# One-hot compares against 16-bit iota rows in a four-layer graph network

### What does this kernel compute?

```python
x = _layernorm(x + _L0_gnn_ref(...))   # attention over the edges: scores, segment softmax, weighted sum
x = _layernorm(x + _L1_gnn_ref(...))   # 2 hops: h = 0.5 * segment_sum(norm * h[src], dst) + 0.5 * x; relu(h) @ W.T + b
x = _layernorm(x + _L2_gnn_ref(...))   # segment_sum(x[src] * eweight, dst) / deg, concatenated with x, @ W.T + b
x = _layernorm(x + _L3_gnn_ref(...))   # 3 hops:
...
        deg = segment_sum(ones_like(src), src, n)     # out-degree
        norm = clip(deg, 1.0, None)[:, None] ** (-0.5)
        result = feature @ W + b
        h = feature
        for i in range(1, 4):
            h = segment_sum((h * norm)[src], dst, n) * norm
            result = result + (h @ W + b)
        return relu(result)
```

### Which lines change?

A 128-wide fp16 copy of the iota row (`iota_h`) is made once, and the 400-wide key row (`key_iota`) is kept in fp16 in half the bytes. The values (up to 400) are whole numbers that fp16 holds exactly. The 128-wide and 32-wide compares of histogram and build read `iota_h`; the one-hots for the destinations (`make_onehot`, fp32 output) are as before. The outputs of the touched compares are bf16 in both versions.

```diff
-        key_iota = w_qkv_t[:, 2 * NT:2 * NT + SC]
+        key_iota = w_qkv_t[:, 2 * NT:2 * NT + SC // 2].bitcast(F16)
+        iota_h = w_qkv_t[:, 2 * NT + SC // 2:2 * NT + SC // 2 + P // 2].bitcast(F16)
...
                         for t in range(TG):
-                            nc.vector.tensor_scalar(oh_hi[:, k, t, :], iota_f[:, 0:32], src_hi[:, bass.ds(g * TG + t, 1)], None, ALU.is_equal)
-                            last = nc.vector.tensor_scalar(oh_lo[:, k, t, :], iota_f[:, :], src_lo[:, bass.ds(g * TG + t, 1)], None,
+                            nc.vector.tensor_scalar(oh_hi[:, k, t, :], iota_h[:, 0:32], src_hi[:, bass.ds(g * TG + t, 1)], None, ALU.is_equal)
+                            last = nc.vector.tensor_scalar(oh_lo[:, k, t, :], iota_h, src_lo[:, bass.ds(g * TG + t, 1)], None,
                                                            ALU.is_equal)
...
-                            V.tensor_scalar(oh_src[:, j * ST + t, :], iota_f[:, :], src_lo[:, bass.ds(tile0[j] + t, 1)], None, ALU.is_equal)
+                            V.tensor_scalar(oh_src[:, j * ST + t, :], iota_h, src_lo[:, bass.ds(tile0[j] + t, 1)], None, ALU.is_equal)
                     dve.wait_ge(key_done, s + 1)
                     for t in range(2 * ST):
                         last = V.tensor_scalar(oh_key[:, t, :], key_iota, key_tile[:, k, t:t + 1], None, ALU.is_equal)
...
+                        V.tensor_copy(iota_h, iota_f[:, :])
                         link(V.tensor_scalar(key_iota[:, 0:P], iota_f[:, :], 1.0, None, ALU.add))
```

### Where does the old version spend its time?

One profiled execution on the slowest core, in us unless ns is written; L12 is line 12 of the kernel. 1 busy time (PEld: TensorE's weight loads), 2 busy tenths in 40 slices (PEclk: granted clock), 3 DMA queues, 4 the chain that ended last, 5 costly groups with the idle time before them and its releaser, 6 DMA issues.

```text
span 3235.8 us, 64248 instructions
## 1 busy us (share of the span) xinstructions
PE 2428.2 (75%) x17807; PEld 1889.7 (58%) x17807; DVE 1981.0 (61%) x6068; ACT 820.1 (25%) x1911; POOL 1707.2 (53%) x1779
## 2 busy tenths in 40 slices
PE   7788888887456656566676665767667899999996
PEld 5444544544456555455555544555555588888875
DVE  3488888886655555567788776788888411111222
ACT  3467766775000000001111110111111311111110
POOL 0577666661677777677777757777777000000000
PEclk9899999997786787788888887888888799999998
DMA  6798877882333333334444433443433222332221
GB/s 205 228 274 254 241 238 232 240 235 67 90 110 110 110 109 110 91 108 126 120 127 127 126 100 96 123 121 119 121 109 110 76 98 100 102 101 93 87 93 62
DMA packets 186024, 435.93 MB, mean 135 GB/s; under 512 B 43251, under 2 KB 89705, under 8 KB 185961
## 3 DMA queue, kind: packets, MB, share of 16 engines
q0 software_dynamic: 93184, 272.74, 28.8%
q1 hardware_dynamic: 89178, 159.17, 15.3%
q10 hardware_dynamic: 3600, 3.28, 0.3%
HBM read 390.51 MB, written 44.51 MB: 134 GB/s over the span
## 4 chain that ended last, share of the span: by engine, by line
PE 35%; issue 20%; POOL 17%; DVE 13%; DMA 6%; ACT 4%; DVEq 4%; SPq 2%; POOLq 0%; ACTq 0%
PE banks L1462 18%; POOL gath L787 17%; DVE gath L2003 3%; PE banks L1305 3%; DMA gath<-h_table,idx_slot 3%; PE banks L1364 2%; PE banks L1352 2%; DVE onehot L1793 2%; PE banks L1209 2%; DVE gath L2000 2%; PE banks L1288 1%; PE banks L1239 1%; DVEq L1991 1%; ACT onehot L880 1%; PE banks L1126 1%
## 5 line engine op out<-in xcount | busy, mean ns | idle before, releaser
L787 POOL DMA_INDIRECT gath<-h_table,idx_slot x1248 | 1250.2, 1002 | 371.4 <-issue 344.6
L1305 PE MATMUL banks<-onehot,gath 128*128 128x128 f32 x4992 | 775.7, 324 | 349.4 <-DMA gath<-h_table,idx_slot 321.1
L1305 PEld LDWEIGHTS banks<-onehot,gath 128*128 128x128 f32 x4992 | 744.7, 236 | 396.8 <-DMA gath<-h_table,idx_slot 313.1
L1462 PE MATMUL banks<-gath,misc 128*128 128x256 bf16 x1875 | 515.9, 275 | 0.0
L1462 PE MATMUL banks<-acc,misc 128*128 128x256 bf16 x2500 | 420.3, 276 | 21.9 <-DMA misc<-counts 12.7
L1364 PE MATMUL banks<-gath 128*128 128x400 bf16 x832 | 216.6, 419 | 237.2 <-DVE gath L2003 237.0
L990 ACT ACTIVATE misc<-banks 128x400 f32 x208 | 93.4, 501 | 841.6 <-PE banks L1364 841.6
L2003 DVE TENSOR_SCALAR gath<-w_qkv 128x400 bf16<-128x400 f32 x832 | 292.2, 421 | 0.0
L1364 PEld LDWEIGHTS banks<-gath 128*128 128x128 bf16 x832 | 90.1, 116 | 342.7 <-DVE gath L2003 266.5
L1462 PEld LDWEIGHTS banks<-acc,misc 128*128 128x128 bf16 x2500 | 243.0, 98 | 68.6 <-issue 15.5
L785 POOL DMA_INDIRECT rh<-kv_table,idx_slot x208 | 215.5, 1036 | 100.1 <-issue 54.1
(11 more groups left out here) (225 smaller groups left out, 3237.4 us busy)
## 6 DMA issues: line engine op xcount, KB each, us to landing
misc<-counts SPq DMA_DIRECT2D x75, 800.0 KB, 4.3
counts<-misc SPq DMA_DIRECT2D x26, 800.0 KB
gath<-h_table,idx_slot POOLq DMA_INDIRECT x1248
rh<-in_dst_rows SPq DMA_DIRECT2D x106, 128.0 KB
w_qkv<-in_ef_t SPq DMA_DIRECT2D x106, 128.0 KB
q_win<-q_table SPq DMA_DIRECT2D x210, 64.0 KB
rh<-mask_dram SPq DMA_DIRECT2D x424, 8.0 KB
kv_table<-onehot SPq DMA_DIRECT2D x25, 256.0 KB, 2.2
```

The lines of the kernel that those rows point to most:

```text
L787: pool.indirect_dma_start(row_slot[:, k, t, :], None, source, row_index).then_inc(gath_done[k][t // HALF], 16)
L1305: last = nc.tensor.matmul(banks[:, 3 * k + c, 0:P], row_slot[:, k, t, c * P:(c + 1) * P], onehot[:, k, t, :], start=(t == 0), stop=(t == T ...
L1462: last = nc.tensor.matmul(banks[:, slot, 0:D], c_slot[:, slot, c, :], parts[n % 2][j][:, c, :], start=(c == 0 and j == 0), stop=(c == NB - ...
```

### How fast was the old version?

| what | value |
|---|---|
| device time, median of 3 | 3248.29 us |
| profiled execution, span | 3235.8 us |
| busy: TensorE matmul, VectorE, ScalarE, GpSimd | 2428.2, 1981.0, 820.1, 1707.2 us |
| GCN1 pass (histogram), roughly | 800 to 1364 us |
| GCN2 pass (counts build), roughly | 1364 to 1948 us |
| SAGE pass (counts build), roughly | 1948 to 2527 us |
| dense hops | from 2527 us to the end |

### What did the forecast say?

The prediction took GpSimd's row gathers to bound the building passes: 3248 us less 20 for shorter gather stalls and 2 for the drains, rounded back to 3228 us, with 3203 to 3248 us 8 times in 10.

### Faster or slower?

The kernel now needs 0.92% more time.

The changed kernel took 3278.54 us (median of 4 runs, 3275.28 to 3287.13); the kernel before took 3247.59 us in runs beside it. The ratio is 1.0092, interval 1.0073 to 1.0112: slower by 0.9%, outside the range of the prediction and on the other side. The profiled execution's span went from 3235.8 to 3278.1 us, by 42.3 us.

What follows compares the result with a forecast made beforehand.

Steps and rivals of the forecast that it cites:

- Gathers set the pace in the building passes, and what VectorE saves turns into idle time: In the two count-building passes GpSimd's row gathers set the pace, so most of VectorE's saving becomes idle time.
- 16-bit rows double the rate of the compares, saving about 115 us in the build: Building passes: sixteen compares fall from 4.4 to about 3.3 us a group, some 115 us of VectorE work over 104 groups.
- The gathers are lengthened by runs of compares; they are the way by which the change reaches the end: Building passes: savings reach the end through gathers' length, whose excess of 0.05 us times 832 gathers is about 41 us.
- A stalled gather waits for the end of the run, so a run a third shorter has half the cost: 20 us back: Building passes: 400-wide compare runs shrink from 2.79 to about 1.95 us, halving the gathers' excess: 20 us back.
- The strongest way to the other side: faster compares hold more tightly what the gathers need, 3260 us: Gathers' excess beside 16-bit compares rises by a third, kernel 3260 us; slower by over 0.2% was given 0.07.
- The histogram pass saves VectorE time only, about 20 us: Histogram pass: about 20 us less VectorE work, in a pass that gathers pace too.
- The drains at the ends of the two building passes get about 1 us shorter each: Ends of both building passes: last group's sums queue behind a strip waiting for compares; about 1 us saved each.

### Why was the prediction wrong?

VectorE works in strips: eight 128-wide compares for the one-hot of the sources (the source run), and right behind them eight 400-wide compares for the one-hot of the key (the key run). The measured cause: the change makes the kernel 0.9% slower because more of GpSimd's row gathers are shut out by VectorE's runs of eight key compares, and in the two passes that build the counts these gathers set the pace. Gathers over 1.2 us rose from 18 to 69 of 832, and all gathers' time over 0.95 us from 59.5 to 102.8 us. By pass that is 28.2 us more in GCN2 and 15.1 us more in SAGE, and the passes grew by 28.7 and 14.2 us; the whole span grew by 42.3 us. The part that did it is the 16-bit iota of the source compares that run right ahead of the key compares, and not the key row: with the key row put back to fp32 the kernel was 1.7% slower than before, with only the key row in 16 bits 0.8% faster.

- *Gathers set the pace in the building passes, and what VectorE saves turns into idle time.* Right. VectorE's busy time fell by 126.1 us and the kernel became slower. TensorE's wait for the key compares fell from 237.0 to 22.7 us, and its wait for gathered rows rose from 118.3 to 340.9 us: one wait was traded for another, as the rows came no sooner. On the chain of work that ended last the gathers' share went from 17% to 28% of the span.

- *16-bit rows double the rate of the compares, saving about 115 us in the build.* Right: 109.8 us (85.0 of the key compares, 24.8 of the source compares). Start to start (medians inside the runs) a key compare takes 233 ns for 338, and a source compare 163 for 196. That is 0.26 ns a column for 0.52, over about 130 ns that stay. The Trainium skill, page "VectorE: DVE Perf Modes", section "Side-by-side: where the cycles go for N=2048 bf16", has modes of two and of four elements a cycle over two ports, the latter for 16-bit data, at 0.96 GHz; by my estimate from these figures an element takes 0.52 and 0.26 ns. The trace agrees.

- *The gathers are lengthened by runs of compares; they are the way by which the change reaches the end.* Right, and it decided the outcome. With a short VectorE instruction put in the middle of each key run the longest gather fell from 2.80 to 1.97 us and the kernel took 3213 us, 25 us less than the kernel before beside it (3238). With source and key compares alternating, the same sixteen instructions in another order, it took 3190 us and no gather was over 1.25 us.

- *A stalled gather waits for the end of the run, so a run a third shorter has half the cost: 20 us back.* This step failed. It took the chance that a run holds a gather to depend on the run's length alone. The price of one long gather did fall, from about 2.1 to 1.4 us over 0.95, but their number went up by 3.8 times. For the key row taken by itself the step holds: with only the key row in 16 bits the kernel took 3216 us for 3238, 21.9 us back. With the source and histogram rows in 16 bits and the key row in fp32 it took 3292 us, 53.8 us lost. So the number of held gathers hangs on the source run ahead of the key run. The prediction treated the source compares as mere VectorE time and never asked what a faster one does to the run behind it.

- *The strongest way to the other side: faster compares hold more tightly what the gathers need, 3260 us.* The right side, priced too low and given too small a chance (0.07 for slower). It had the excess rise by a third; it rose by 73%. It too named no source run: faster key compares by themselves were a gain.

- *The histogram pass saves VectorE time only, about 20 us.* Right: its two compares fell by 25.7 us (233.8 to 208.1), that pass ended 2.9 us earlier, and its share of the change was harmless. With 16-bit key row and histogram but fp32 source compares the kernel took 3217 us, 15 us less than before; with the histogram in fp32 as well, 3216 us, 22 us less.

- *The drains at the ends of the two building passes get about 1 us shorter each.* Missed, and small: from the last gather of GCN2 to the first of SAGE it was 29.4 us before and 31.0 us after, and from SAGE's last gather to its last strip product 6.9 and 8.5 us. Each is from one execution.

Why a faster source run matters was settled only as far as this: it is what stands immediately ahead of the key run. With a short reduction between source run and key run, which puts the key run off by some 0.13 us, the changed kernel took 3197 us with 17 long gathers; with the same instruction ahead of both runs it took 3265 us with 57, though the key run started as late (the kernel before took 3232 us beside both). A copy of the fp32 row beside the 16-bit rows gave 3217 us, so the place isn't it. Nor is it a shift of the gathers: of those that started 0.25 to 0.10 us ahead of the key run, 21 of 22 were held in the changed kernel and 0 of 19 before. One idea is that the key run takes over a hold from the source run. This speaks for it: in the changed kernel 45 of the 51 key runs behind a source run of about 1.38 to 1.40 us held a gather, and 24 of the 53 behind a longer one, while with the pause between the runs it was 3 of 52 and 14 of 52. But no record shows the hold itself, and it can't be all: with the pause between them 16 of the 17 held gathers started inside the key run. It stays open, as it does why the histogram's short compares in the GCN1 pass, 32 and 128 wide with 16-bit inputs, never hold a gather (the longest of that pass took 1.12 us in the changed kernel), and why alternating compares don't.

The Trainium skill, page "SBUF — State Buffer", section "Who interferes with whom", says that VectorE's two-port modes and GpSimd share one pair of ports, that the first to issue gets it whole, and that the other blocks. By that rule a DMA whose descriptors GpSimd makes should stall beside compares in these modes, and the traces agree: two gathers beside key runs took 2.27 and 2.49 us for the usual 0.95. Who comes first decides less simply here: the first of these two gathers had started 0.20 us ahead of the key run and was held all the same. That page has the pair held for one instruction; here gathers waited over several of them, up to 2.7 us behind compares of about 0.3 to 0.4 us each, so for this case the measurement decides and the unit to reason with is the run.

### What carries over to other kernels?

Where GpSimd issues gathers that set the pace, count its long instructions before touching VectorE, and look at what runs in each of them: a mean of 1.01 us hid 18 gathers of up to 3.65 us. A faster VectorE instruction can cost more than it saves when it stands right ahead of such a run: here the faster source compares saved 24.8 us of VectorE's time, and with them and the histogram's in 16 bits, and the key row in fp32, the kernel took 53.8 us more. Try to break such runs, by alternating them with another kind of instruction or by one short reduction between them: alternating made this kernel 1.5% faster than it was before the change, with no instruction more.

### What did the runs show of the hardware that was not expected?

- A gather held by a run of VectorE key compares is held to the end of the run, over up to seven borders between instructions, and ends either about 0.12 us or about 0.82 us after it. So ended all 69 long gathers of the changed kernel and 16 of the 18 of the kernel before (the other two ended 1.54 us ahead of the run's end). The Trainium skill, page "SBUF — State Buffer", section "A bandwidth-pool intuition that's wrong (but worth ruling out)", states "blocked until DVE-end + ~115 ns"; the traces agree for the gathers held near their end (0.12 us), with the end of the run in place of that of one instruction.
- It is one or the other. A key run in 16 bits that holds a gather takes 1.94 to 1.96 us in the changed kernel; one that lets gathers pass mostly takes 1.96 to 2.2 us. VectorE pays up to 0.27 us in one case, GpSimd 0.6 to 1.85 us in the other.
- One reduction of 0.21 us that moves the key run by 0.13 us cuts the number of long gathers from 69 to 17 when it stands between the two runs, and only to 57 when it stands ahead of both.
